# Moving copies and a mask of a recurrence to the turn of its block

## The chip, the cores and the metric

One Trainium2 chip; the program runs on all 8 cores at once, each core with its own engines: TensorE (PE), VectorE (DVE), ScalarE (ACT), GpSimd (POOL) and SyncE (SP), which issues DMAs. The metric is the device time in microseconds of the slowest core.

## The reference

A two-layer decoder on 16 batches of 128 tokens with 128 channels. After a first attention and a layer norm comes the part that matters here, a recurrence over the 128 tokens: each batch has a state matrix W that starts at its context, and each token changes it.

```python
def step(W, x_t):
    pre = jnp.einsum('boi,bi->bo', W, x_t)
    y_t = jax.nn.sigmoid(pre)
    dW = jnp.einsum('bo,bi->boi', y_t, x_t) - (y_t ** 2)[..., None] * W
    W_new = W + lr * dW
    return (W_new, y_t)
...
_, m_traj = lax.scan(step, W_init, jnp.swapaxes(X, 0, 1))
```

Its outputs y go, after a layer norm, through a sparse feed-forward layer, a windowed attention, a cross attention and a mixture of experts, each with a residual and a layer norm.

## The kernel before

Every core computes the first attention and the recurrence for all 16 batches; only the stages behind the recurrence are divided, two batches to a core. All 16 batches lie side by side in the free dimension, the 128 output channels on the partitions.

The recurrence never forms W. Since W changes by outer products, a token's `pre` is a sum over earlier tokens of a gram (x_s . x_t) times a coefficient of s, plus the start's share. The 128 steps are cut into NBLK = 16 blocks of C = 8 steps.

**A step** (s of block k): ACT takes the sigmoid of PN (L916, into YC), its square (L921) and a copy into the coefficients CF (L922). DVE runs a scan (L991) that gives the next PN, multiplies the grams of the block with y (L1003), decays and adds the rows of W (L983, L1015, L1019; here `W` is the name of a PSUM tile that holds the sums of the steps to come) and decays the coefficients (L983 on CF).

**The turn** from block k - 1 to k: PE transposes the coefficients (L835), ACT copies them to cTk (L910), PE multiplies them with the masked gram of the near block (L839, L840) and DVE adds t0 (L971, L972, L975), which frees the first sigmoid. Before that DVE makes t0 from rp (L962) and a reciprocal RA (L967).

**Far parts.** rp is a PSUM tile with the share of all blocks further back, for two blocks at a time. In odd blocks PE fills it: the start's share (L817, L818), 16 products of UT with the stored grams GF (L880), and a product of u of the last block with the masked gram gm (L884). In even blocks it adds one more product (L858). u comes from POOL (U, L771: coefficients times RA), is transposed by PE (`transpose_u`, L848), copied by ACT to uTk (L927) and sent to UT by a DMA on SP (L797).

**Near grams.** PE computes the grams of a block with the blocks behind it, `grams(k, j)` (L810) into gp[0] (384 columns) or gp[1] (256), ACT copies them to graw (L932), POOL multiplies them by `same`, which keeps the pairs of equal batch (the mask, L759 and L763, into gm). In the kernel before, a pair of grams is made in each even block: grams(k, 0) ahead of `transpose_u`, grams(k + 1, 1) behind it; both are copied and masked in steps 1 and 2 of that block. POOL also copies y to YT, in time order (L775). `keep_next` (L903) copies a band of stored grams into W for the next block, behind step 3; the stored grams reach GW by DMA.

**keep_clock** (L139): matmuls without use. In even blocks, 8 of them follow each sigmoid from step 3 on (`beside_steps`).

The order is written out by hand: each engine has its own list of instructions, in order, and each instruction waits for semaphores. A wait therefore holds all that follows on the same engine. `need(eng, sem, value)` is a wait that is left out for values of zero or less. `slot(k, j)` is an engine's part of block k, with j = k % 2.

Of the kernel before, what the change touches and what calls it, by code (L numbers as in the profile page):

```python
# [12 lines left out]
ALU = mybir.AluOpType  # L13
# [6 lines left out]
P = 128  # L20
# [18 lines left out]
C = 8  # L39
# [14 lines left out]
def need(eng, sem, value):  # L54

    if value <= 0:
        return
    eng.wait_ge(sem, value)


def decoder_program(nc, a, out):
    with ExitStack() as ctx:
# [472 lines left out]
        def recurrence(XTt, YT, more_loads):  # L535
# [23 lines left out]
            with ExitStack() as scope:  # L559
# [191 lines left out]
                @block.gpsimd  # L751
                def _(pool):
                    def slot(k, j):
                        if j == 0:


                            pool.wait_ge(gram_kept, k + 1)
                            need(pool, rp_ready, k // 2)
                            nc.gpsimd.tensor_tensor(gm[0][:], graw[0][:], same[:].unsqueeze(1).to_broadcast([P, 3, CB]),  # L759
                                                    ALU.mult).then_inc(masked_ready, 1)  # L760
                            pool.wait_ge(gram_kept, k + 2)
                            need(pool, rpb_ready, k // 2 + 1)
                            nc.gpsimd.tensor_tensor(gm[1][:], graw[1][:], same[:].unsqueeze(1).to_broadcast([P, 2, CB]),  # L763
                                                    ALU.mult).then_inc(masked_ready, 1)

                        if k < NBLK - 2:

                            pool.wait_ge(ra_ready, k + 1)
                            pool.wait_ge(cy_ready, C * k + C)
                            need(pool, ut_ready, k)  # L770
                            nc.gpsimd.tensor_tensor(U[:], coefs(j, slice(1, 1 + C)), RA[:].unsqueeze(1).to_broadcast([P, C, B]),  # L771
                                                    ALU.mult).then_inc(u_ready, 1)

                        pool.wait_ge(y_ready, C * k + C)
                        nc.gpsimd.tensor_copy(YT[:, C * k:C * k + C, :], fresh(j, slice(0, C))).then_inc(yt_ready, 1)  # L775

                    blocks(pool, slot)
# [27 lines left out]
                def _(pe):  # L805
# [14 lines left out]
                    w0x(slice(0, 2 * C)).then_inc(rpb_ready, 1)  # L820

# [6 lines left out]
                    def slot(k, j):  # L828
# [12 lines left out]
                        if j == 0:  # L841
                            grams(k, 0)

# [6 lines left out]
                        if j == 0:  # L850
                            if after_a_block:
                                transpose_u()
                            grams(k + 1, 1)
                            if after_a_block:
# [4 lines left out]
                                                 start=False, stop=True, skip_group_check=True).then_inc(rpb_ready, 1)  # L859

                                pe.wait_ge(rest_ready, RESTS * k + 1)
                                beside_steps(k, range(3, C))
# [27 lines left out]
                def _(act):  # L890
# [5 lines left out]

                    def keep_next(k, j):
# [7 lines left out]
                    def slot(k, j):  # L905
                        first_block = k == 0
                        if not first_block:

                            act.wait_ge(ct_ready, k)
                            nc.scalar.copy(cTk[:, 1 - j, :], ctp).then_inc(ct_kept, 1)  # L910
                        for s in range(C):

                            act.wait_ge(p_ready, C * k + s + 1)
                            if s == 0:
                                need(act, yt_ready, k - 1)
# [7 lines left out]
                            if s == 0 and 0 < k < NBLK - 1:  # L923
# [4 lines left out]
                            if j == 0 and s in (1, 2):  # L928

                                act.wait_ge(gram_ready, k + s)  # L930
                                need(act, masked_ready, k + s - 2)
                                nc.scalar.copy(graw[s - 1][:], gp[s - 1][:, 0:4 - s, :]).then_inc(gram_kept, 1)  # L932
                            if s == 3 and k + 1 < NBLK:
                                keep_next(k + 1, 1 - j)

                    blocks(act, slot)

# [868 lines left out]
```

## Time and profile before

| | us |
|---|---|
| median of 3 runs | 568.96 (568.02 to 569.52) |
| the profiled execution's own time | 567.91 |
| its span, slowest core (core 2) | 566.1 |
| of the span: ahead of the recurrence's first sigmoid | 261.9 |
| of the span: first sigmoid to last sigmoid of the recurrence | 159.0 |
| busy over the span: PE, DVE, ACT, POOL | 477.5, 415.5, 378.9, 143.5 |

The page of the profile gives busy times by engine; the views used here are the list of cores, the sums by stretch, the order of time of one stretch, the list of waits and the groups by line. Times of a row are microseconds from the span's start. A bracket at the end of a row is the idle time of that engine just before, with what ended it. The granted clock of TensorE is 1.0 at 2.4 GHz and 0.5 at 1.2 GHz. Matmuls of 32-bit floats have two records each.

### The profile page before, as it was taken

Reading aid. Unit: us, or ns where it says so; the run is one execution under the profiler, and the core shown is the slowest. Engines: PE = TensorE matmul, PEld = TensorE weight load, DVE = VectorE, ACT = ScalarE, POOL = GpSimd, SP = SyncE. Lnnn points to the kernel's source line nnn. Section 1 sums busy time; section 2 is a strip of 40 time slices with the busy share of each in tenths; the row PEclk is TensorE's granted clock in tenths of the full one; section 3 lists DMA queues with packets and bytes.
Section 4 is the critical chain, followed back from the end, with each engine's and each line's share of the span. In section 5 each row is a group of like instructions: output and inputs, shape, how many; then the busy total and the mean of one; then the engine's idle time right before and its main releaser. Section 6 shows DMA issues by size and latency. Waiting matters only on the chain. (4 is left out here: it accounts for less than half of the span.)

```text
span 566.1 us, 10335 instructions; the slowest of 8 cores (559.9 to 566.1 us)
## 1 busy us (share of the span) xinstructions
PE 477.5 (84%) x2515; PEld 371.4 (66%) x2515; DVE 415.5 (73%) x2014; ACT 378.9 (67%) x1376; POOL 143.5 (25%) x181
## 2 busy tenths in 40 slices
PE   5999999999999999862577977877779279898896
PEld 3777888888888887661365765766664146555794
DVE  1799888989899998465686787777767776353765
ACT  2699999999999999523554554555554537383762
POOL 0244334433443325131112012111103760000000
PEclk8899999999999999976575576566679669788999
DMA  8770000000000000254012112222000000000000
GB/s 173 203 224 1 1 1 2 1 2 0 2 0 2 1 2 1 61 186 116 5 45 85 45 46 79 64 56 89 0 2 1 0 2 0 1 1 1 1 1 11
DMA packets 9124, 21.44 MB, mean 38 GB/s; under 512 B 2508, under 2 KB 5384, under 8 KB 8296
## 3 DMA queue, kind: packets, MB, share of 16 engines
q1 hardware_dynamic: 8984, 20.25, 13.0%
q10 hardware_dynamic: 80, 0.52, 0.4%
q8 instruction: 21, 0.34, 0.3%
q14 instruction: 39, 0.32, 0.2%
HBM read 19.79 MB, written 0.19 MB: 35 GB/s over the span
## 5 line engine op out<-in xcount | busy, mean ns | idle before, releaser
L394 ACT ACTIVATE a_P<-a_E,a_least 128x128 f32<-128x128 f32 x256 | 99.9, 395 | 0.0
L241 POOL TENSOR_TENSOR a_P<-a_P,a_rl 128x512 f32<-128x512 f32 x64 | 66.7, 1042 | 122.4 <-DVE a_rl L485 122.4
L492 DVE CUSTOM_DVE_ANT_0 a_E<-a_sp,causal 128x128 f32<-128x128 f32 x256 | 58.0, 283 | 0.5 <-PE a_sp L146 0.5
L916 ACT ACTIVATE rec_YC<-rec_PN 128x32 f32<-128x32 f32 x128 | 29.8, 233 | 42.5 <-DVE rec_PN L991 26.9
L444 DVE TENSOR_TENSOR a_ZL<-a_zp,a_ZH 128x512 fp32r<-128x512 f32 x57 | 39.5, 692 | 17.7 <-ACT a_ZH L380 15.9
L139 PE MATMUL rec_np<-still 128*128 128x128 bf16 x344 | 34.7, 274 | 18.3 <-ACT rec_YC L916 17.9
L394 ACT ACTIVATION_READ_ACCUMULATOR a_P<-a_E,a_least 128x1 f32 x256 | 49.1, 192 | 0.0
L511 DVE TENSOR_TENSOR a_PTL<-a_tp,a_PTH 128x512 fp32r<-128x512 f32 x64 | 43.6, 682 | 3.2 <-ACT a_PTH L420 3.0
L139 PEld LDWEIGHTS rec_np<-still 128*128 128x128 bf16 x344 | 28.0, 124 | 25.2 <-issue 13.3
L523 DVE TENSOR_TENSOR a_OL<-a_op,a_OH 128x512 fp32r<-128x512 f32 x64 | 43.6, 681 | 1.0 <-ACT a_OH L426 1.0
L426 ACT CAST a_OH<-a_op 128x512 fp32r<-128x512 f32 x64 | 37.8, 590 | 6.0 <-PE a_op L146 3.1
L983 DVE SCALAR_TENSOR_TENSOR rec_CF<-rec_sq,rec_CF 128x16 f32<-128x16 f32 (+7 forms) x128 | 34.6, 270 | 7.2 <-ACT rec_sq L921 7.0
L329 PE MATMUL a_tp<-ident,a_P 128*128 128x128 f32 x256 | 38.5, 272 | 0.7 <-POOL a_P L241 0.7
L991 DVE TENSOR_TENSOR_SCAN rec_PN<-rec_YC,rec_W 128x64 f32<-128x64 f32 x112 | 31.5, 281 | 9.0 <-ACT rec_YC L916 8.9
L420 ACT CAST a_PTH<-a_tp 128x512 fp32r<-128x512 f32 x64 | 37.8, 591 | 0.3 <-PE a_tp L329 0.3
L329 PEld LDWEIGHTS a_tp<-ident,a_P 128*128 128x128 f32 x256 | 31.7, 141 | 9.3 <-POOL a_P L241 1.5
L880 PEld LDWEIGHTS rec_rp<-rec_GF,rec_UT 128*128 128x128 f32 x192 | 35.6, 287 | 0.0
L880 PE MATMUL rec_rp<-rec_GF,rec_UT 128*128 128x16 f32 x192 | 35.1, 331 | 0.0
L380 ACT CAST a_ZH<-a_zp 128x512 fp32r<-128x512 f32 x57 | 33.4, 586 | 1.5 <-PE a_zp L146 1.4
L921 ACT ACTIVATE rec_sq<-rec_YC 128x16 f32<-128x16 f32 x128 | 29.4, 230 | 4.1
L144 PE MATMUL a_op<-a_PTH,a_XSH 128*128 128x512 f32 x64 | 30.8, 481 | 0.3 <-DVE a_PTL L511 0.2
L771 POOL TENSOR_TENSOR rec_U<-rec_CF,rec_RA 128x128 f32<-128x128 f32 x14 | 6.4, 455 | 96.4 <-DVE rec_RA L967 96.4
(332 smaller groups left out, 1346.3 us busy)
## 6 DMA issues: line engine op xcount, KB each, us to landing
rec_GW<-gstore SPq DMA_DIRECT2D x15, 512.0 KB, 4.1
DWT<-in_dwT SPq DMA_DIRECT2D x1, 1664.0 KB, 9.7
GP<-in_gpT SPq DMA_DIRECT2D x1, 1664.0 KB, 10.9
UP<-in_upT SPq DMA_DIRECT2D x1, 1664.0 KB, 14.7
CTXT<-in_ctxT SPq DMA_DIRECT2D x1, 1024.0 KB, 8.8
XT<-in_xT SPq DMA_DIRECT2D x1, 768.0 KB, 11.2
rec_UT<-rec_uTk SPq DMA_DIRECT2D x12, 64.0 KB
CTXT<-in_wk ACTq DMA_DIRECT2D x1, 512.0 KB, 6.2
```

The costliest lines, as they stand in the source:

```text
L139: nc.tensor.matmul(bank_ap, still[:, 0:P], still[:, 0:columns], start=True, stop=True)
L241: nc.gpsimd.tensor_tensor(Pb[:, n % 3], Pb[:, n % 3], rl[:, n % 2, :].unsqueeze(2).to_broadcast([P, HU, S]), ALU.mult).then_inc(pn_ready, 1)
L329: ins = nc.tensor.transpose(tp[n % 2][:, h, :], Pb[:, n % 3, h, :], ident[:])
L394: ins = nc.scalar.activation(Pb[:, n % 3, h, :], Eb[:, n % 2, h, :], ACT.Exp, scale=-1.0, bias=least[:, n % 2, h:h + 1], accum_out=total[: ...
L420: nc.scalar.copy(PTH[:, n % 2], tp[n % 2][:]).then_inc(pth_ready, 1)
L426: nc.scalar.copy(OH[:, n // 4 % 2, :, n % 4, :], op[n % 2][:]).then_inc(oh_ready, 1)
L444: nc.vector.tensor_tensor(ZL[:, m // 4 % 2, m % 4], z_bank(m)[:], ZH[:, m // 4 % 2, m % 4].bitcast(F32), ALU.subtract).then_inc(zl_ready, 1)
L492: ins = nc.vector.tensor_tensor_reduce(Eb[:, n % 2, h, :], sp[n % 2][:, h, :], nmask[:], 1.0, MOST, ALU.add, ALU.min, accum_out=least[:, n ...
L511: nc.vector.tensor_tensor(PTL[:, n % 2], tp[n % 2][:], PTH[:, n % 2].bitcast(F32), ALU.subtract).then_inc(ptl_ready, 1)
L523: nc.vector.tensor_tensor(OL[:, n // 4 % 2, :, n % 4, :], op[n % 2][:], OH[:, n // 4 % 2, :, n % 4, :].bitcast(F32), ALU.subtract).then_in ...
L880: ins = nc.tensor.matmul(rp[:, b, :], UT[:, b, :], GF[:, C * k + C:C * k + 3 * C, b], start=False, stop=False, skip_group_check=True)
L983: decay = lambda to, src, m: nc.vector.scalar_tensor_tensor(to, square.to_broadcast([P, m, B]), 1.0, src, ALU.subtract, ALU.mult, reverse0 ...
```

## The change

- POOL: the two masks, both at the start of an even slot, become one `mask(g)` per slot, behind U; mask(0) stays ahead in slot 0. The copy of y to YT leaves POOL.
- PE: grams(0, 0) is made before the loop. In even slots the order becomes `transpose_u`, the product into rp, grams(k + 1, 1), grams(k + 2, 0), and the keep-clock matmuls start at step 4.
- ACT: the gram's copy and `keep_next` go to the end of a block, one gram a block (gram 0 behind step 1 of block 0); the copy of y to YT comes to ACT, behind the copy of the transposed coefficients; the copy of the transposed u goes from behind step 0 to behind step 1.

```diff
--- before.py
+++ after.py
@@ -750,19 +750,20 @@
                 @block.gpsimd
                 def _(pool):
+                    def mask(g):
+                        width = 3 - g % 2
+                        pool.wait_ge(gram_kept, g + 1)
+                        if g % 2 == 0:
+                            need(pool, rp_ready, g // 2)
+                        else:
+                            need(pool, rpb_ready, g // 2 + 1)
+                        nc.gpsimd.tensor_tensor(gm[g % 2][:], graw[g % 2][:], same[:].unsqueeze(1).to_broadcast([P, width, CB]),
+                                                ALU.mult).then_inc(masked_ready, 1)
                     def slot(k, j):
-                        if j == 0:
-                            pool.wait_ge(gram_kept, k + 1)
-                            need(pool, rp_ready, k // 2)
-                            nc.gpsimd.tensor_tensor(gm[0][:], graw[0][:], same[:].unsqueeze(1).to_broadcast([P, 3, CB]),
-                                                    ALU.mult).then_inc(masked_ready, 1)
-                            pool.wait_ge(gram_kept, k + 2)
-                            need(pool, rpb_ready, k // 2 + 1)
-                            nc.gpsimd.tensor_tensor(gm[1][:], graw[1][:], same[:].unsqueeze(1).to_broadcast([P, 2, CB]),
-                                                    ALU.mult).then_inc(masked_ready, 1)
+                        if k == 0:
+                            mask(0)
                         if k < NBLK - 2:
                             pool.wait_ge(ra_ready, k + 1)
@@ -770,9 +771,8 @@
                             need(pool, ut_ready, k)
                             nc.gpsimd.tensor_tensor(U[:], coefs(j, slice(1, 1 + C)), RA[:].unsqueeze(1).to_broadcast([P, C, B]),
                                                     ALU.mult).then_inc(u_ready, 1)
-                        pool.wait_ge(y_ready, C * k + C)
-                        nc.gpsimd.tensor_copy(YT[:, C * k:C * k + C, :], fresh(j, slice(0, C))).then_inc(yt_ready, 1)
+                        if k < NBLK - 2:
+                            mask(k + 1)
                     blocks(pool, slot)
@@ -818,6 +818,7 @@
                         return nc.tensor.matmul(rp[:], identR[:], W0X[1][:, :, t], start=False, stop=False, skip_group_check=True)
                     w0x(slice(0, 2 * C)).then_inc(rpb_ready, 1)
+                    grams(0, 0)
                     def beside_steps(k, steps):
                         for s in steps:
@@ -838,9 +839,6 @@
                             pe.wait_ge(ct_kept, k)
                             nc.tensor.matmul(np0, cTk[:, 1 - j, :], gm[1 - j][:, 0, 0:2 * B], start=True, stop=True).then_inc(near_ready, 1)
                             nc.tensor.matmul(np_rest, cTk[:, 1 - j, :], gm[1 - j][:, 0, 2 * B:], start=True, stop=True).then_inc(near_ready, 1)
-                        if j == 0:
-                            grams(k, 0)
                         def transpose_u():
                             pe.wait_ge(u_ready, k)
@@ -850,16 +848,19 @@
                         if j == 0:
                             if after_a_block:
                                 transpose_u()
-                            grams(k + 1, 1)
                             if after_a_block:
                                 pe.wait_ge(t0_ready, k)
                                 pe.wait_ge(ut_kept, k)
                                 nc.tensor.matmul(rp[:, :, C:2 * C], uTk[:, 1, :], gm[1][:, 1, :].rearrange("p (t b) -> p b t", b=B),
                                                  start=False, stop=True, skip_group_check=True).then_inc(rpb_ready, 1)
+                            grams(k + 1, 1)
+                            if k < NBLK - 2:
+                                grams(k + 2, 0)
+                            if after_a_block:
                                 pe.wait_ge(rest_ready, RESTS * k + 1)
-                                beside_steps(k, range(3, C))
+                                beside_steps(k, range(4, C))
                             return
                         if k == NBLK - 1:
@@ -894,6 +895,17 @@
                     nc.scalar.copy(W[0][:, 1:C, :, 2], gbp[:, 0:NEXT].rearrange("p (t b) -> p t b", b=B)).then_inc(next_ready, 1)
                     nc.scalar.copy(GB[:], gbp[:, NEXT:NG]).then_inc(gb_kept, 1)
+                    def keep_gram(g):
+                        act.wait_ge(gram_ready, g + 1)
+                        need(act, masked_ready, g - 1)
+                        nc.scalar.copy(graw[g % 2][:], gp[g % 2][:, 0:3 - g % 2, :]).then_inc(gram_kept, 1)
+                    def keep_y(k):
+                        act.wait_ge(y_ready, C * k + C)
+                        nc.scalar.copy(YT[:, C * k:C * k + C, :], fresh(k % 2, slice(0, C))).then_inc(yt_ready, 1)
                     def keep_next(k, j):
                         act.wait_ge(g_landed[k % GRING], landed_by(k))
@@ -908,11 +920,10 @@
                             act.wait_ge(ct_ready, k)
                             nc.scalar.copy(cTk[:, 1 - j, :], ctp).then_inc(ct_kept, 1)
+                            keep_y(k - 1)
                         for s in range(C):
                             act.wait_ge(p_ready, C * k + s + 1)
-                            if s == 0:
-                                need(act, yt_ready, k - 1)
                             nc.scalar.activation(YC[:, j, s, :, 2:4], PN[:, :, 3].unsqueeze(2).to_broadcast([P, B, 2]),
                                                  ACT.Sigmoid).then_inc(y_ready, 1)
@@ -920,20 +931,19 @@
                             need(act, fin_ready, C * k + s - 1)
                             nc.scalar.activation(sq[:, s % 2], YC[:, j, s, :, 2], ACT.Square, scale=LR ** 0.5).then_inc(sq_ready, 1)
                             nc.scalar.copy(CF[:, j, 1 + s, :], YC[:, j, s, :, 2]).then_inc(cy_ready, 1)
-                            if s == 0 and 0 < k < NBLK - 1:
+                            if s == 1 and 0 < k < NBLK - 1:
                                 act.wait_ge(ut_ready, k)
                                 need(act, ut_landed[1 - j], 8 * (k - 2 + j))
                                 nc.scalar.copy(uTk[:, 1 - j, :], utp[:]).then_inc(ut_kept, 1)
-                            if j == 0 and s in (1, 2):
-                                act.wait_ge(gram_ready, k + s)
-                                need(act, masked_ready, k + s - 2)
-                                nc.scalar.copy(graw[s - 1][:], gp[s - 1][:, 0:4 - s, :]).then_inc(gram_kept, 1)
-                            if s == 3 and k + 1 < NBLK:
-                                keep_next(k + 1, 1 - j)
+                            if s == 1 and k == 0:
+                                keep_gram(0)
+                        if k < NBLK - 1:
+                            keep_gram(k + 1)
+                            keep_next(k + 1, 1 - j)
                     blocks(act, slot)
+                    keep_y(NBLK - 1)
                 @block.vector
                 def _(dve):
```

## Rows read from the trace of the kernel before

All times are of one profiled execution. In the order of time a row has its start, its length, the engine, the line, what it writes and reads, and its shapes.

**Rows 1.** List of cores: span of each, mean granted clock of TensorE

```profile
core 1: 564.8 us, clock 0.839
core 2: 566.1 us, clock 0.841
```

**Rows 2.** Stretches, core 2: length; busy PE PEld DVE ACT POOL; clock; DMA

```profile
311.83:321.90 10.07, 9.62 (x44) 8.93 (x43) 7.12 (x49) 5.14 (x28) 0.80 (x2) 0.50 0.11 24
...
332.78:341.58 8.80, 7.48 (x42) 6.49 (x42) 7.08 (x49) 5.16 (x27) 0.80 (x2) 0.63 0.24 67
...
261.91:420.90 158.99, 119.70 (x691) 96.46 (x690) 121.60 (x761) 85.44 (x443) 24.98 (x45) 0.62 0.18 53
```

**Rows 3.** Order of time, core 2, block 7: start, us, engine; sigmoids 2, 4

```profile
334.38 0.23 ACT L916 ACTIVATE rec_YC<-rec_PN 128x32 f32<-128x32 f32 x1
...
336.27 0.23 ACT L916 ACTIVATE rec_YC<-rec_PN 128x32 f32<-128x32 f32 x1 [0.16 <-DVE rec_PN L991]
```

**Rows 4.** Order of time, core 2, block 8: sigmoids 0 to 2, idle

```profile
341.58 0.23 ACT L916 ACTIVATE rec_YC<-rec_PN 128x32 f32<-128x32 f32 x1 [1.08 <-DVE rec_PN L971]
341.58 1.54 PE L810 MATMUL rec_gp<-XTt 128*128 128x384 f32 x2
...
343.37 0.27 ACT L927 COPY rec_uTk<-rec_utp 128x128 f32<-128x128 f32 x1 [1.19 <-PE rec_utp L848]
...
344.42 0.23 ACT L916 ACTIVATE rec_YC<-rec_PN 128x32 f32<-128x32 f32 x1
```

**Rows 5.** Order of time, core 2, block 8: masks on POOL, sigmoid 4

```profile
344.60 1.00 POOL L759 TENSOR_TENSOR rec_gm<-rec_graw,rec_same 128x384 f32<-128x384 f32 x1 [3.57 <-ACT rec_graw L932]
...
344.69 0.95 DVE L983 SCALAR_TENSOR_TENSOR rec_CF<-rec_sq,rec_CF 128x32 f32<-128x32 f32 x1
...
345.55 0.72 POOL L763 TENSOR_TENSOR rec_gm<-rec_graw,rec_same 128x256 f32<-128x256 f32 x1
345.56 0.28 DVE L991 TENSOR_TENSOR_SCAN rec_PN<-rec_YC,rec_W 128x64 f32<-128x64 f32 x1
345.76 0.65 DVE L1003 TENSOR_TENSOR rec_gt<-rec_GW,rec_YC 128x64 f32<-128x64 f32 x1
...
347.20 0.23 ACT L916 ACTIVATE rec_YC<-rec_PN 128x32 f32<-128x32 f32 x1 [0.57 <-DVE rec_PN L991]
```

**Rows 6.** List of waits, recurrence, core 1, then 2: total us, times, longest

```profile
DVE rec_t L962 <- PE rec_rp L884: 1.4, 2, 0.9
...
DVE rec_t L962 <- PE rec_rp L884: 2.3, 3, 0.9
```

**Rows 7.** Order of time, core 2, turn from block 7 to block 8

```profile
338.80 0.23 ACT L916 ACTIVATE rec_YC<-rec_PN 128x32 f32<-128x32 f32 x1 [0.18 <-DVE rec_PN L991]
...
340.24 0.45 POOL L771 TENSOR_TENSOR rec_U<-rec_CF,rec_RA 128x128 f32<-128x128 f32 x1 [7.98 <-DVE rec_RA L967]
340.24 0.27 ACT L910 COPY rec_cTk<-rec_ctp 128x128 f32<-128x128 f32 x1 [0.84 <-PE rec_ctp L835]
...
341.36 0.18 DVE L971 TENSOR_TENSOR rec_PN<-rec_ctp,rec_t 128x16 f32<-128x16 f32 x1 [1.21 <-PE rec_ctp L839]
...
342.19 0.31 DVE L1003 TENSOR_TENSOR rec_gt<-rec_GW,rec_YC 128x96 f32<-128x96 f32 x1
```

**Rows 8.** Groups by line and shape, recurrence, core 2: busy us, mean ns

```profile
L932 ACT COPY rec_graw<-rec_gp 128x384 f32<-128x384 f32 x8 | 3.8, 473 | 0.0
...
L903 ACT COPY rec_W<-rec_GW 128x112 f32<-128x112 f32 x15 | 3.7, 247 | 0.0
```

**Rows 9.** Order of time, core 1: turn from block 2 to block 3

```profile
290.23 0.23 ACT L916 ACTIVATE rec_YC<-rec_PN 128x32 f32<-128x32 f32 x1
...
292.65 0.23 ACT L916 ACTIVATE rec_YC<-rec_PN 128x32 f32<-128x32 f32 x1 [0.85 <-DVE rec_PN L971]
```

**Rows 10.** Order of time, PE of core 2, end of block 4

```profile
306.33 3.91 PE L139 MATMUL rec_np<-still 128*128 128x128 bf16 x32 [0.22 <-ACT rec_YC L916]
310.03 0.42 PE L835 MATMUL rec_ctp<-ident,rec_CF 128*128 128x128 f32 x1
```

## The prediction

> **What bounds the kernel now.** The list of cores comes first: all eight run the same program, core 2 is the slowest with 566.1 us; core 1 has 564.8 and, as shown below, the least to gain [rows 1]. The change touches only the recurrence, so the next view is the sums by stretch: from the first sigmoid (L916) to the last it takes 158.99 us on core 2 [rows 2]. In that stretch no engine is full: DVE is busy 121.6 of 159 us, PE 119.7, ACT 85.4, POOL 25.0 [rows 2]. It is a chain, sigmoid on ACT, scan on DVE, next sigmoid, eight steps a block and then a turn (transpose of the coefficients, near product, add), sixteen times over. So I read the order of time and measure everything from one L916 to the next.
>
> The blocks are not alike. In block 7 (odd), steps 0 to 2 take 334.38 - 332.78 = 1.60 us and steps 2 to 4 take 336.27 - 334.38 = 1.89 [rows 2, 3]. In block 8 (even), the same steps take 344.42 - 341.58 = 2.84 and 347.20 - 344.42 = 2.78 [rows 4, 5]. Two causes stand in the rows:
> - The first 1.24 us: ACT sits idle 1.19 us ahead of its copy of u (L927) until PE has transposed u. PE had put the gram of 384 columns (L810, 1.54 us) in front of that transpose, and the next sigmoid is queued behind the copy [rows 4].
> - The other 0.89 us: two masks on POOL run in the middle of the steps (L759 1.00 us, L763 0.72). While each runs, one DVE instruction that reads two tiles in SBUF ends only with the mask: L983 on the coefficients takes 0.95 us, L1003 0.65, and the scan and the sigmoid stand behind them. The scan (L991), which reads W from PSUM and starts 0.01 us after the second mask, takes its usual 0.28 [rows 5].
>
> Odd blocks have a third state. Block 7 takes 8.80 us at a mean granted clock of 0.63, block 5 takes 10.07 at 0.50, that is 1.2 GHz throughout [rows 2]. There the 16 far products and L884 come so late that DVE's first instruction of the turn, L962, waits for PE. The list of waits has this 3 times on core 2 and 2 times on core 1, up to 0.9 us [rows 6]: so many odd blocks are slow there.
>
> **The change, part by part.**
>
> *Masks.* mask(k + 1) now stands right behind U(k) on POOL. In the turn into block 8, U runs from 340.24 to 340.69, so the wide mask would end near 341.69 and the narrow one near 341.4. DVE's next instruction with two SBUF tiles is L1003 at 342.19, 0.5 us after that; what comes before it (L971 at 341.36, then two adds and the scan) reads one operand from PSUM [rows 7]. If they behave as the scan did [rows 5], they are not held. So 0.89 us goes from each of the 7 even blocks 2 to 14. In block 0 mask(0) stays where it was, and only the second mask goes: 0.4. POOL has nothing behind the mask but the next U, a block later.
>
> *PE order.* In even blocks the transpose of u stands directly behind the near products, as in odd blocks. The next product into rp (L858) waits for u's copy, and the two grams stand behind L858 and the 32 keep-clock matmuls behind them. Who waits for the grams is ACT at the end of the block, see below.
>
> *Copy of u, one step later.* PE then has u transposed about 0.5 us after sigmoid 0, and ACT comes to the copy after step 1, near +1.1. No wait is left, and steps 0 to 2 fall to the 1.60 us of block 7: 1.24 us in each of 7 even blocks. The copy itself (0.27) fits: in block 7 it stood inside the same 1.60. In even blocks u's DMA on SP comes earlier than before (copy at +1.1 against 343.37 - 341.58 = +1.79), in fast odd blocks some 0.3 later, for a product two blocks on. In slow odd blocks the wait for u is hidden anyway, as PE's chain sets their 10.07.
>
> *Work moved to the turn on ACT.* At the end of a block: gram copy (0.47), then the copy into W (0.25) [rows 8]; after cTk's copy: y's 128x128 copy, unseen on ACT; the nearest row is cTk's own copy of that size, 0.27 [rows 7]. The cover: ACT idles 0.84 us ahead of cTk and the copies ask 0.72 or less; behind cTk it waits for L971, from 340.51 to 341.58, 1.07 us against 0.27 [rows 4, 7]. I take 0. If the cover were gone, it would be 0.99 us at each of 15 turns. The bound below nothing: none of these copies was on the path in odd blocks before, so nothing is gained there.
>
> The wait that is new is that for the gram, with cTk's copy and all of the next block queued behind it. In an even block L858 begins near +1.7, and even with 1.54 us for each gram the one needed is there at +3.9, against sigmoid 7 at +6.0. In an odd block the gram was made a block earlier.
>
> *Clock.* Eight of the 40 keep-clock matmuls of an even block go, but the string becomes closer: L858, grams and keep-clock matmuls run on without a gap from +1.7 to the turn, while the block is 2.1 us shorter. Two prices hang on the clock. (a) Even turn: on core 1, at the end of block 2, it took 292.65 - 290.23 = 2.42 us [rows 9]; in the turn from block 7 to 8, 341.58 - 338.80 = 2.78 [rows 4, 7]; and where the keep-clock string runs at 1.2 GHz it pushes the transpose back (32 matmuls take 3.91 us, L835 follows at 310.03) [rows 10], which puts the turn at about 3.0 by 0.2 us of delay. The new string ends later at 1.2 GHz, but it should bring the clock to 2.4 GHz before the turn in most blocks. Between a gain of 0.4 and a loss of 0.2 a turn I take 0.2 gained: 1.4 us over 7. (b) Odd blocks: those of 8.80 entered their far products at the high clock, for which the close string just ahead of them speaks. I take all six as 8.80: 10.07 - 8.80 = 1.27 each, 3.8 us on core 2 and 2.5 on core 1. If this cover is gone, it costs 1.27 for each of the six.
>
> The Trainium skill (TensorE: Matmul & The Clock Gate, "Loop structure matters more than you think") says that a PE which waits between its matmuls goes cold; taking eight keep-clock matmuls out and a wait for ACT in front of the grams speaks, by that rule, for slow odd blocks, which is rival A. The trace does not decide it: no run here shows this order.
>
> *Sum.* Core 2: 7 x (1.24 + 0.89) = 14.9; block 0 0.4; odd blocks 3.8; turns 1.4; together 20.5, so 566.1 - 20.5 = 545.6. Core 1: 14.9 + 0.4 + 2.5 + 1.4 = 19.2, so 564.8 - 19.2 = 545.6. The profiled execution took 567.91 us, 1.8 above its span; the median of the runs is 568.96, 2.9 above it. With that the median becomes **548.5 us**. The stages behind start earlier and are not changed.
>
> **The rivals.**
> - A, the far products stay at 1.2 GHz: the odd blocks take 10.07 in all six. Core 1 loses its 2.5 and pays 4 x 1.27 = 5.1 for the others: 545.6 + 7.6, median 556.1. For it: half of the odd blocks are so now, and eight matmuls go. Against: a closer string in a shorter block.
> - B, the masks hold DVE in the turn: L971 would wait from 341.36 until 341.69, 0.33 us at 7 turns; at the other 7 the narrow mask costs between 0.05 and 0.4 (the fast turn), say 0.2. Together 3.7: 552.2. Against: the scan beside L763.
> - C, it does not do what it says: u still comes late and ACT waits for it at step 1. 7 x 1.24 = 8.7 back: 557.2.
> - D, ACT's work at the turn lies on the path: 15 x 0.99 = 14.9 back: 563.4.
> - E, slower than before: the gram is late and ACT stands in front of cTk with the whole recurrence behind it. It decides from sigmoid 7 + 0.5, some +6.5, on; to eat 20.5 us the 15 turns must each lose 1.4, so grams near +7.9, 4 us later than worked out above. Then over 569.
>
> **How the numbers follow.** Chances: forecast 0.73, A 0.10, B 0.06, C 0.04, D 0.04, E 0.03. The forecast's own range: 544.7 if all 14 turns between such blocks took 2.42 (7 x 0.16 more for the even ones, 7 x 0.36 for the odd, 3.7 in all), 551.3 if each even turn lost 0.2 instead of winning it. With A and B the range is 544.7 to 556.5, which leaves out C, D and E, 0.11. A measurement of this kernel tells 0.3%, 1.7 us, from no change. Faster by more: all but E, 0.97; a third of E may fall within: 0.01; slower 0.02.
>
> **What would show it.** Right: steps 0 to 2 of even blocks 1.60, steps 2 to 4 1.89, no L983 or L1003 beyond 0.35 us outside block 0, no idle time ahead of L927 in even blocks, odd blocks near 8.8, the recurrence near 138 us on every core. Wrong: idle time of DVE for L884 at the odd turns (A), DVE's L971 or L972 stretched beside POOL (B), idle time of ACT ahead of L927 at step 1 (C), cTk's copy later than 1.44 us after sigmoid 7 without idle time ahead of it (D), idle time ahead of the gram copy (E).

## The result, and the profile after

| | before | after |
|---|---|---|
| median | 569.05 us (568.02 to 569.52) | 548.94 us (548.65 to 549.59) |
| ratio, 95% interval | | 0.9651 [0.9634, 0.9667] |
| the profiled execution's own time | 567.91 | 548.99 |
| its span, slowest core | 566.1 (core 2) | 547.2 (core 5) |
| recurrence, first to last sigmoid, mean of 8 cores | 158.26 (156.9 to 159.5) | 139.56 (138.7 to 140.1) |

Lines have moved in the kernel after: the sigmoid is L927 (was L916), u's copy L938, cTk's copy L922, the gram's copy L902, y's copy L907, the copy into W L915, the mask L761, the adds of the turn L981, L982 and L985, the scan L1001, L1013 was L1003, L993 was L983. Recurrence and step times in the tables are worked out from the starts of the sigmoids. Below, the medians of e4, e8 and f11 each include one execution in which the cores of one die show a lower granted clock; their ratios leave it out.

List of cores of the kernel after, as [rows 1]:

```profile
core 1: 544.4 us, clock 0.863
core 2: 546.7 us, clock 0.860
...
core 5: 547.2 us, clock 0.859
```

Stretches of core 2 after, as [rows 2] (length; busy PE, PEld, DVE, ACT, POOL; clock; DMA): blocks 5, 7 and 8 and the whole recurrence.

```profile
307.86:316.66 8.80, 6.10 (x42) 5.03 (x42) 7.07 (x49) 5.83 (x29) 1.52 (x3) 0.74 0.24 69
325.28:334.08 8.80, 6.10 (x43) 5.03 (x42) 7.07 (x49) 5.84 (x30) 1.52 (x3) 0.72 0.23 67
334.08:342.64 8.56, 6.77 (x47) 4.93 (x47) 7.03 (x50) 5.75 (x29) 1.05 (x3) 0.69 0.24 72
262.88:402.87 139.99, 103.02 (x635) 81.00 (x634) 112.13 (x761) 91.01 (x457) 18.94 (x29) 0.64 0.20 61
```

The recurrence of this core is 158.99 - 139.99 = 19.0 us shorter. Block 5, the slow odd block of before (10.07), takes 8.80, and block 8 takes 8.56 us where it took 11.11 from sigmoid to sigmoid. DVE lost 9.5 us of busy time with the same 761 instructions. By the lengths of the instructions, 8.6 us of it are the two groups that were held beside the masks: the decay of 32 coefficient columns (16 instructions, 8.8 us before and 3.4 after) and the product with 64 gram columns (16, 7.1 and 4.0). Order of time, core 2 after, from block 7 into block 8, as [rows 3 to 5, 7]:

```profile
325.83 3.20 PE L881 MATMUL rec_rp<-rec_GF,rec_UT 128*128 128x16 f32 x28
...
331.29 0.23 ACT L927 ACTIVATE rec_YC<-rec_PN 128x32 f32<-128x32 f32 x1 [0.19 <-DVE rec_PN L1001]
...
331.80 0.47 ACT L902 COPY rec_graw<-rec_gp 128x384 f32<-128x384 f32 x1
...
332.17 0.26 ACT L915 COPY rec_W<-rec_GW 128x112 f32<-128x112 f32 x1
...
332.22 0.47 PE L836 MATMUL rec_ctp<-ident,rec_CF 128*128 128x128 f32 x1 [2.25 <-DVE rec_CF L993]
...
332.73 0.27 ACT L922 COPY rec_cTk<-rec_ctp 128x128 f32<-128x128 f32 x1 [0.30 <-PE rec_ctp L836]
332.89 0.42 ACT L907 COPY YT<-rec_YC 128x128 f32<-128x128 f32 x1
...
333.14 1.00 POOL L761 TENSOR_TENSOR rec_gm<-rec_graw,rec_same 128x384 f32<-128x384 f32 x1
...
333.56 0.72 PE L841 MATMUL rec_np<-rec_gm,rec_cTk 128*128 128x96 f32 x2
...
333.85 0.19 DVE L981 TENSOR_TENSOR rec_PN<-rec_ctp,rec_t 128x16 f32<-128x16 f32 x1 [1.20 <-PE rec_ctp L840]
...
333.95 0.19 DVE L982 TENSOR_TENSOR rec_W<-rec_ctp,rec_t 128x32 f32<-128x32 f32 x1
...
334.08 0.23 ACT L927 ACTIVATE rec_YC<-rec_PN 128x32 f32<-128x32 f32 x1 [0.76 <-DVE rec_PN L981]
334.32 0.27 DVE L985 TENSOR_TENSOR rec_W<-rec_np,rec_t 128x96 f32<-128x96 f32 x1 [0.18 <-PE rec_np L841]
...
334.80 0.23 ACT L927 ACTIVATE rec_YC<-rec_PN 128x32 f32<-128x32 f32 x1
...
335.31 0.26 ACT L938 COPY rec_uTk<-rec_utp 128x128 f32<-128x128 f32 x1
...
335.81 0.23 ACT L927 ACTIVATE rec_YC<-rec_PN 128x32 f32<-128x32 f32 x1 [0.25 <-DVE rec_PN L1001]
...
337.70 0.23 ACT L927 ACTIVATE rec_YC<-rec_PN 128x32 f32<-128x32 f32 x1 [0.32 <-DVE rec_PN L1001]
```

Four things are to be seen. u's copy (L938) has no idle time ahead of it, where it had 1.19 us [rows 4]. The mask lies in the turn, and L981 and L982 beside it take 0.19 us each. ACT's three copies of the turn leave 0.30 us idle ahead of cTk and 0.76 ahead of the sigmoid: the cover has shrunk from 0.84 and 1.08 [rows 4, 7] but holds. And steps 0 to 2 take 335.81 - 334.08 = 1.73 us, not 1.60, because the second near product (L841) takes 0.72 us and DVE's L985 waits 0.18 for it.

List of waits, core 2 after, as [rows 6] (total us, times, longest):

```profile
DVE rec_PN L981 <- PE rec_ctp L840: 17.2, 15, 1.6
...
ACT rec_cTk L922 <- PE rec_ctp L836: 5.7, 15, 0.9
...
DVE rec_W L985 <- PE rec_np L841: 1.6, 9, 0.2
```

The wait of DVE for the last product into rp, 2.3 us in [rows 6], has no entry any more: no odd block is slow.

### The profile page after: what moved, and what is told of

It reads as the page before. It is cut to its first block and busy times, and to the rows that moved or that the text cites. A ratio compares the mean times of both kernels' runs of the same rounds, so it can differ in the third digit from the quotient of the medians.

```text
span 547.2 us, 10207 instructions; the slowest of 8 cores (542.0 to 547.2 us)
## 1 busy us (share of the span) xinstructions
PE 458.0 (84%) x2459; PEld 354.7 (65%) x2459; DVE 405.5 (74%) x2014; ACT 384.6 (70%) x1392; POOL 136.9 (25%) x164
## 5 line engine op out<-in xcount | busy, mean ns | idle before, releaser
L927 ACT ACTIVATE rec_YC<-rec_PN 128x32 f32<-128x32 f32 x128 | 29.8, 233 | 38.9 <-DVE rec_PN L1001 27.7
L993 DVE SCALAR_TENSOR_TENSOR rec_CF<-rec_sq,rec_CF 128x16 f32<-128x16 f32 (+7 forms) x128 | 29.0, 226 | 7.3 <-ACT rec_sq L932 7.1
L1001 DVE TENSOR_TENSOR_SCAN rec_PN<-rec_YC,rec_W 128x64 f32<-128x64 f32 x112 | 31.3, 280 | 2.2 <-ACT rec_YC L927 2.2
L139 PEld LDWEIGHTS rec_np<-still 128*128 128x128 bf16 x288 | 25.5, 130 | 8.9 <-issue 4.4
L1125 POOL TENSOR_TENSOR rstd<-rstd,half 128x4 f32<-128x4 f32 (+1 forms) x8 | 7.1, 890 | 88.9 <-DVE rstd L1581 64.1
L139 PE MATMUL rec_np<-still 128*128 128x128 bf16 x288 | 27.5, 277 | 1.8 <-ACT rec_YC L927 1.2
L144 PE MATMUL a_sp<-a_ZH,a_XH 128*128 128x512 f32 x64 | 25.4, 397 | 0.7 <-DVE a_ZL L444 0.7
```

The source lines that it names most:

```text
L139: nc.tensor.matmul(bank_ap, still[:, 0:P], still[:, 0:columns], start=True, stop=True)
L144: nc.tensor.matmul(out_ap, lh, rh, start=start, stop=False)
```

## The experiments

All edits start from the kernel after. "Recurrence" is the mean over the eight cores of the profiled execution; the kernel after has 139.56. Times are medians, with the ratio to the kernel before, which ran beside each.

**Order on PE, and the place of u's copy.** The change took away the wait for u in two ways at once. e1_gram_first puts the gram of 384 columns back ahead of u's transpose (ACT's wait for its gram changes with it):

```diff
                         if j == 0:
+                            if k < NBLK - 2:
+                                grams(k + 2, 0)
                             if after_a_block:
                                 transpose_u()
...
                             grams(k + 1, 1)
-                            if k < NBLK - 2:
-                                grams(k + 2, 0)
```

> The changed kernel, but in even blocks the gram of 384 columns stands ahead of the transpose of u again; the copy of u stays behind step 1. Theory Q (the wait of ACT for u is a queue on PE; what counts is only when u is there against when ACT comes to the copy): u is transposed near +1.75 us after sigmoid 0, ACT comes near +1.1, so ACT idles about 0.65 ahead of the copy, sigmoid 2 comes near +1.96 instead of +1.74, 0.2 us in each of 7 even blocks: 1.5 us, about 550.5. Rival O (the order on PE alone carries the gain, the later place of the copy nothing): the whole 1.1 us of each even block comes back, 7.7 us, about 556.6.

Measured: 549.93 us, 0.9695 [0.9651, 0.9739], recurrence 139.57: nothing lost. Order of time, core 5, block 8 (u's copy is L938 there too):

```profile
332.21 1.54 PE L810 MATMUL rec_gp<-XTt 128*128 128x384 f32 x2
332.21 0.23 ACT L927 ACTIVATE rec_YC<-rec_PN 128x32 f32<-128x32 f32 x1 [0.76 <-DVE rec_PN L981]
...
332.94 0.23 ACT L927 ACTIVATE rec_YC<-rec_PN 128x32 f32<-128x32 f32 x1
333.54 0.42 PE L846 MATMUL rec_utp<-ident,rec_U 128*128 128x128 f32 x1
...
334.00 0.27 ACT L938 COPY rec_uTk<-rec_utp 128x128 f32<-128x128 f32 x1 [0.46 <-PE rec_utp L846]
334.16 0.24 ACT L927 ACTIVATE rec_YC<-rec_PN 128x32 f32<-128x32 f32 x1
```

ACT does wait here, 0.46 us at step 1, and sigmoid 2 comes 0.2 us later (step 1 takes 1.22 instead of 1.01). But step 2 takes 0.76 instead of 0.97, so it is regained at once: DVE sets that step, and it did not stand still with ACT. The loss of 1.5 us that theory Q worked out did not come. e2_copy_step0 undoes the other half:

```diff
-                            if s == 1 and 0 < k < NBLK - 1:
+                            if s == 0 and 0 < k < NBLK - 1:
```

> The changed kernel, but the copy of u is behind step 0 again; the order on PE stays. Theory Q: u is transposed near +0.5, ACT comes to it near +0.6, no or next to no idle time; steps 0 to 2 stay at 1.74, within 0.7 us of 548.9. Rival L (the later place of the copy carries the gain): ACT idles again, up to 1.1 us in each of 7 even blocks, up to 556.6.

Measured: 549.65 us, 0.9676 [0.9648, 0.9705], recurrence 138.61: nothing lost here either. The recurrence is even 0.95 us shorter, nearly all of it in the even turns (2.46 us in the mean against 2.59, times 7); 7 of their 56 take more than 2.5 us, where 21 do in the kernel after. So the later place of the copy, a part of the change, gained nothing beside the new order on PE; whether it cost these 0.95 us is not shown by one execution, and the time (549.65) does not show it. e3_both makes both edits, and the wait of before is back:

> The changed kernel with both undone: the gram of 384 columns ahead of the transpose of u and the copy behind step 0. Theory Q: steps 0 to 2 of even blocks are back at 2.84 us, 7 x 1.1 = 7.7 us, about 556.6, with about 1.2 us of idle time of ACT ahead of each of these copies. If the sum of the first two were the sum of this one, the two edits would be independent; theory Q says that either one alone takes nearly all of the wait.

Measured: 560.83 us, 0.9876 [0.9842, 0.9910], recurrence 149.13. Order of time, core 5, block 8:

```profile
340.28 1.54 PE L810 MATMUL rec_gp<-XTt 128*128 128x384 f32 x2
340.28 0.23 ACT L927 ACTIVATE rec_YC<-rec_PN 128x32 f32<-128x32 f32 x1 [0.76 <-DVE rec_PN L981]
...
342.07 0.27 ACT L938 COPY rec_uTk<-rec_utp 128x128 f32<-128x128 f32 x1 [1.19 <-PE rec_utp L846]
342.23 0.23 ACT L927 ACTIVATE rec_YC<-rec_PN 128x32 f32<-128x32 f32 x1
```

The same 1.19 us as [rows 4] stand ahead of the copy. So either half alone takes the wait away, and the two together are worth 9.6 us of recurrence: 7 x 0.69 = 4.8 from steps 0 to 2 of even blocks (2.43 against 1.74), 6 x 0.55 = 3.3 from odd blocks (mean 9.47 against 8.92, 23 of 48 of them slow again) and 7 x 0.2 = 1.4 from even turns (2.79 against 2.59). About half of the price is thus paid in the clock, not in the wait: by the granted clock at a block's first sigmoid, all 23 slow odd blocks here were entered at 1.2 GHz, and all 25 others at 2.4. The median rose by 11.9 us, 2 more than the recurrence; the profiled execution (558.60 us) lies 9.6 above that of the kernel after, as its recurrence does, so the rest lies between executions.

**Masks and ACT's copies.** e4_mask_mid leaves everything as it is but lets the mask start only after sigmoid 1 of the block:

```diff
                         if k < NBLK - 2:
+                            pool.wait_ge(y_ready, C * (k + 1) + 2)
                             mask(k + 1)
```

> The changed kernel, but each mask waits on POOL until sigmoid 1 of the block is out, so that it runs in the middle of the steps; all copies on ACT stay at the turn. Theory S (a DVE instruction with two SBUF inputs stands still while POOL's mask reads SBUF): L1013 or L993 is stretched to the end of each mask, steps 1 to 3 grow by 0.4 to 0.7 us in each of 14 blocks, 5.6 to 9.8 us, 554.5 to 558.7; instructions with an operand in PSUM keep their length. Rival T (the 0.89 us came from ACT's gram copies between the sigmoids): no change, 548.9.

Measured: 555.08 us, 0.9774 [0.9744, 0.9803], recurrence 144.52, 5.0 more. Order of time, core 5, block 8 (lines behind the edit are one higher):

```profile
336.54 0.99 POOL L761 TENSOR_TENSOR rec_gm<-rec_graw,rec_same 128x384 f32<-128x384 f32 x1 [1.93 <-ACT rec_YC L928]
...
336.84 0.72 DVE L994 SCALAR_TENSOR_TENSOR rec_CF<-rec_sq,rec_CF 128x16 f32<-128x16 f32 x1
337.49 0.27 DVE L1002 TENSOR_TENSOR_SCAN rec_PN<-rec_YC,rec_W 128x64 f32<-128x64 f32 x1
...
337.79 0.23 ACT L928 ACTIVATE rec_YC<-rec_PN 128x32 f32<-128x32 f32 x1 [0.80 <-DVE rec_PN L1002]
```

The decay of 16 coefficients takes 0.72 us beside the mask, as in [rows 5], against 0.17 in the kernel after, and step 1 grows from 1.01 to 1.56 in even blocks and to 1.30 in odd ones (narrow mask): 7 x 0.55 + 7 x 0.28 = 5.8, of which the even turns give 7 x 0.12 = 0.8 back (2.47 against 2.59). It is the place of the mask that costs, not its length. Rival T, that ACT's gram copies were the price, is out: they did not move. e5_act_mid takes the two copies of ACT out of the turn again:

```diff
+                            if s == 3 and k < NBLK - 1:
+                                keep_next(k + 1, 1 - j)
+                            if s == 4 and k < NBLK - 1:
+                                keep_gram(k + 1)
-                        if k < NBLK - 1:
-                            keep_gram(k + 1)
-                            keep_next(k + 1, 1 - j)
```

> The changed kernel, but ACT's copies leave the turn: the copy into W stands behind step 3 and the gram's copy behind step 4; masks stay behind U on POOL. Theory S: nothing, within 1 us of 548.9 (each of the copies fits into its step, ACT is at most 0.9 us busy in a step of 0.88 to 0.92). Rival T (ACT's copies between the sigmoids were the cost): 0.3 to 0.4 us in each of 15 blocks, 4.5 to 6 us, 553.5 to 555.

Measured: 549.54 us, 0.9675 [0.9656, 0.9695], recurrence 139.73, no difference. e6_y_pool gives y's copy back to POOL, behind the mask, and ACT's first sigmoid of a block waits for it again:

```diff
                             mask(k + 1)
+                        pool.wait_ge(y_ready, C * k + C)
+                        nc.gpsimd.tensor_copy(YT[:, C * k:C * k + C, :], fresh(j, slice(0, C))).then_inc(yt_ready, 1)
...
-                            keep_y(k - 1)
```

> The changed kernel, but the copy of y to YT is on POOL again, behind the mask. By the rows of before, where L983 kept its length beside such a copy, nothing changes: within 0.7 us of 548.9. Rival (a DVE instruction with two SBUF inputs is held by POOL's copy too): POOL's copy now runs 0.4 us from about 1.1 to 1.5 us after U begins, just ahead of the first product of the block; at most 0.2 us at 14 blocks, 2.8 us.

Measured: 549.36 us, 0.9676 [0.9657, 0.9695], recurrence 139.68. None of the three copies is on the path at either place; the cover that the prediction named holds.

**The keep-clock matmuls.** e7_no_keep takes all of them out, e8_keep3 has the string start at step 3 again:

```diff
-                                beside_steps(k, range(4, C))
+                                beside_steps(k, range(C, C))
```

> The changed kernel without the keep-clock matmuls in the even blocks (they compute nothing that is used). Theory K (the close string of grams and keep-clock matmuls brings the clock to 2.4 GHz for the turn and for the far products of the odd block): the odd blocks 3 to 13 go to 10.07 us, 6 x 1.27 = 7.6, and the even turns to 2.78, 7 x 0.18 = 1.3; together about 8.9, 557.8, at a granted clock of 0.5 nearly throughout the recurrence. Rival (the shorter block alone, or the grams, keep the clock up): within 1 us of 548.9.

Measured: 560.00 us, 0.9871 [0.9850, 0.9891], recurrence 147.26, 7.7 more. All 48 odd blocks from block 3 on are slow, 10.03 us in the mean. Stretch of core 5, block 7 (columns as above):

```profile
326.96:337.04 10.08, 9.63 (x44) 8.94 (x43) 7.03 (x49) 5.85 (x30) 0.96 (x2) 0.50 0.06 20
```

and its far products in the order of time:

```profile
328.40 5.99 PE L881 MATMUL rec_rp<-rec_GF,rec_UT 128*128 128x16 f32 x28
```

The 28 records take 5.99 us instead of the 3.20 of the kernel after. So the string in the even block pays in the next block: it is what brings the far products to 2.4 GHz, and PE's own load there does not, although it is busy 9.63 of 10.08 us.

> The changed kernel with eight more keep-clock matmuls in each even block, from step 3 as before (they compute nothing that is used). Theory K: the odd blocks are at the high clock already, so nothing is won there; the string ends later where it starts at 1.2 GHz, so the even turn may lose up to 0.3 us: between -0.5 and +2 us of 548.9. Rival (taking out step 3's matmuls is part of what the change won by freeing the turn): +0.4 us a turn, 2.8 us.

Measured: 550.85 us, 0.9696 [0.9673, 0.9720], recurrence 140.19. Eight more matmuls an even block bring nothing to odd blocks (8.92) and 0.1 us to each even turn as a loss (2.68 against 2.59, at worst 3.48).

**Can the odd turn be had at 2.4 GHz?** In the kernel after, PE is idle for 2.25 us ahead of the transpose of the coefficients at an odd turn, and that transpose takes 0.47 us; at the end of block 8 it takes 0.33 behind the string. But the clock had fallen before PE stood idle. Stretches of core 2 after, from the start of block 7 (columns as above):

```profile
325.28:328.90 3.62, 3.62 (x36) 3.62 (x35) 3.61 (x27) 2.55 (x14) 0.17 (x1) 1.00 0.00 0
328.90:329.90 1.00, 1.00 (x4) 0.26 (x3) 1.00 (x10) 0.68 (x4) 0.00 (x0) 0.65 0.00 0
329.90:331.00 1.10, 0.07 (x1) 0.00 (x0) 1.06 (x9) 0.81 (x5) 0.00 (x0) 0.50 0.41 86
```

The mean clock of 0.65 in the second stretch means that it fell there, with PE busy for all of it and for all of the block until then (3.62 of 3.62 us). In 30 of the 48 odd blocks the clock falls earlier still, among the far products, and in all 48 it is down by the turn. All 48 odd turns take 2.78 or 2.79 us, the fast even ones 2.41. f9_keep_odd fills the gap of odd blocks with 24 useless matmuls (and has u's copy behind step 0, as e2):

```diff
                                          start=False, stop=True, skip_group_check=True).then_inc(rp_ready, 1)
+                        pe.wait_ge(rest_ready, RESTS * k + 1)
+                        beside_steps(k, range(5, C))
```

> The changed kernel with the copy of u behind step 0, and keep-clock matmuls (they compute nothing that is used) behind steps 5 to 7 of odd blocks as well. Theory K says that a turn costs 2.42 us where TensorE runs at 2.4 GHz and 2.79 where it runs at 1.2, and that steps 0 to 2 take 1.60 instead of 1.74 behind a fast turn. Odd turns stand at 2.79 in all runs so far. If these three groups are enough to bring the clock up before the odd turn, 7 x (0.37 + 0.14) = 3.6 us go, about 545; but they come only after some 3 us of far products with 16 columns each, so I expect a fast turn in about one of three: 1 us, 547.5. Rival (the odd turn is not set by the clock): 0.

Measured: 557.32 us, 0.9810 [0.9787, 0.9832], recurrence 143.03 (138.1 to 147.2): a loss, which neither theory had. Odd turns go from 2.41 to 5.50 us. Order of time, core 0, end of block 9 (lines behind the edits are two higher):

```profile
346.69 2.75 PE L139 MATMUL rec_np<-still 128*128 128x128 bf16 x24
349.23 0.42 PE L836 MATMUL rec_ctp<-ident,rec_CF 128*128 128x128 f32 x1
...
349.69 0.27 ACT L924 COPY rec_cTk<-rec_ctp 128x128 f32<-128x128 f32 x1 [3.01 <-PE rec_ctp L836]
```

In this block, at 1.2 GHz throughout, the far products came late; the added string then stands in front of the transpose for 2.75 us, and ACT waits 3.01. The 8 odd blocks that were entered at 1.2 GHz have turns of 4.8 to 5.5 us. Where the clock is high, blocks of 8.40 to 8.55 us do come. f10_keep_far1 and f11_keep_far2 add one or two matmuls behind each far product from the fifth on to f9:

```diff
                                 if b == 2:
                                     transpose_u()
+                                if b == 4:
+                                    pe.wait_ge(rest_ready, RESTS * k + 1)
+                                if b >= 4:
+                                    keep_clock(np1[:], 1, D)
```

> As the last one, and one keep-clock matmul of 128 columns behind each far product from the fifth on. Theory K: TensorE stays at 2.4 GHz from the even turn through the far products to the odd turn; odd turns 2.42, steps 0 to 2 of even blocks 1.60, even turns 2.42: up to 7 x (0.37 + 0.14 + 0.1) = 4.3 us, 544.6. Rival P (the far products get longer by the inserted matmuls and become the bound): where the clock is at 1.2 GHz the odd block grows from 10.07 by 12 x 0.11 = 1.3; with all of them so 6 x 2.5 = 15 us, 564.

> As the last one with two keep-clock matmuls behind each far product. Theory K: if one each leaves some odd turns slow, two bring more of them to 2.42, at no cost as long as the far products end before sigmoid 7 (16 x 0.19 + 24 x 0.06 = 4.5 us from the block's start): 544 to 546. Rival P: the clock falls in some blocks all the same, and those grow by 2.6 us each: up to 570.

Measured: 558.54 us, 0.9835 [0.9806, 0.9865], and 559.86 us, 0.9850 [0.9821, 0.9880], recurrence 146.57 and 144.62 (the latter from 136.2 to 152.1 by core). In the latter odd turns take 2.41 or 2.42 us in 34 of the 48 blocks and 6.05 to 7.40 in the other 14. What stayed open was which of the two additions makes the long ones. g12_far2_only has the two matmuls behind each far product, without the string of 24 and with u's copy behind step 1:

> The changed kernel with two useless matmuls behind each far product from the fifth on, and with no others added (the copy of u stays behind step 1, no string behind rp in odd blocks). In the kernels before this one the odd block got a string of 24 as well, and odd turns of 5 to 7 us came. Theory Q: it is the string of 24 behind the last product into rp that stands in front of the coefficient transpose; without it the turn stays short, and the far products run at the high clock as they do in the changed kernel. Then odd turns fall to 2.4 to 2.8 us, odd blocks to 8.5 to 8.9, even blocks to 8.5 to 8.8, the recurrence to 136.5 to 139.5 and the time to 546 to 549. Theory R: any useless matmul in an odd block adds to the queue of an engine that is already full there; at 1.2 GHz each of the 24 takes 0.12 us, so an odd block grows by up to 2.4 us where the clock falls. Then odd blocks come to 9.3 to 11, the recurrence to 142 to 152 and the time to 553 to 562.

Measured: 548.37 us (546.87 to 550.23), 0.9650 [0.9628, 0.9672], recurrence 138.04 (137.0 to 140.0). 33 of the 48 odd turns from block 3 on fall to between 2.41 and 2.5 us, the longest is 3.53; odd blocks take 8.67 in the mean. So it was the string of 24, as the rows of f9 show it in front of the transpose. The copy's place, the other difference to f11, does not make long odd turns by itself: in e2 all 48 take 2.78 to 2.80. Stretches of core 4, blocks 7 and (nearly) 9:

```profile
320.69:329.12 8.43, 6.70 (x67) 5.57 (x66) 7.08 (x50) 5.83 (x30) 1.03 (x3) 0.99 0.24 71
338.00:346.49 8.49, 6.47 (x65) 5.50 (x64) 6.96 (x48) 5.60 (x30) 0.98 (x2) 0.97 0.25 73
```

These blocks run at a clock of 0.99 and 0.97, where block 7 of the kernel after had 0.72; over all 48 odd blocks the mean is 0.95 against 0.68. By the recurrence this kernel is 1.5 us shorter than the kernel after; by the time (0.6 us, inside both intervals) it can't be told from it.

The same run settles step 0. Order of time, core 4, turns into block 4 and into block 10 (these lines are up to four higher):

```profile
294.49 0.44 PE L841 MATMUL rec_np<-rec_gm,rec_cTk 128*128 128x96 f32 x2
...
294.97 0.27 DVE L989 TENSOR_TENSOR rec_W<-rec_np,rec_t 128x96 f32<-128x96 f32 x1
...
345.99 0.69 PE L841 MATMUL rec_np<-rec_gm,rec_cTk 128*128 128x96 f32 x2
...
346.72 0.27 DVE L989 TENSOR_TENSOR rec_W<-rec_np,rec_t 128x96 f32<-128x96 f32 x1 [0.17 <-PE rec_np L841]
```

Both turns took 2.41 us. With the second near product at 0.44 us, step 0 of the block takes 0.58; with 0.69, DVE waits 0.17 and it takes 0.72.

## Why the prediction came out

The forecast was 548.5 us, measured 548.94. By its terms, on core 2 (us):

| term | forecast | measured |
|---|---|---|
| steps 0 to 2, 7 even blocks | 8.7 | 7.69 |
| steps 2 to 4, 7 even blocks | 6.2 | 6.16 |
| block 0 | 0.4 | 0.39 |
| odd blocks 3 to 13 | 3.8 | 3.40 |
| even turns | 1.4 | 1.46 |
| last block | 0 | -0.10 |
| recurrence | 20.5 | 19.0 |

- **Masks**: right, in size and in mechanism. L981 and L982 take 0.19 us beside the mask, and e4 shows the hold where the mask meets a DVE instruction with two tiles in SBUF. Rival B did not come. The Trainium skill (SBUF — State Buffer, "Who interferes with whom") has the rule: a DVE instruction with two SBUF inputs contends with one of GpSimd that reads SBUF; one with at most a single SBUF input, outside the 2-port modes, does not. The trace agrees for the masks, by these numbers.
- **Wait for u**: the mechanism was right, the size was off, and this is the step that missed: "steps 0 to 2 fall to the 1.60 us of block 7". They fell to 1.74 in the mean of all even blocks, 7 x 0.14 = 1.0 us less gain. Block 7 was the wrong measure: it is entered from an even block, behind the keep-clock string, an even block from an odd one, where the clock has fallen before the turn and the near products run at 1.2 GHz. Step 0 then waits for the second of them, a wait that lay hidden under the longer one before. The two causes named for this gain, PE's order and the later copy, turned out to be alternatives (e1, e2), not both needed. Rival C did not come.
- **ACT's copies**: taken as 0, measured as 0 (e5, e6); rivals D and E did not come. y's copy takes 0.42 us instead of the estimated 0.27, and 0.76 us are still idle behind it.
- **Even turns**: 0.2 each was a choice between bounds, and 2.59 against 2.82 in the mean bears it out. It is a mixture: 2.41 or 2.42 where the string of 32 was short enough (2.73 us in block 8), 2.58 to 3.08 in 21 of the 56, where more of it ran at 1.2 GHz (3.60 us in block 12, turn 3.05) and it stood in front of the transpose; on this core these are blocks 2, 12 and 14.
- **Odd blocks**: none of 48 is slow, where 21 were, and the mechanism named for it is borne out. All 21 slow odd blocks of before were entered at 1.2 GHz and all 27 others at 2.4; in the kernel after all 48 are entered at 2.4. e7 shows that it is the string ahead that does this; rival A did not come. On core 2 they gave 3.4 and not 3.8 us: of the three odd blocks of 10.07, block 13 fell to 8.89 and block 9 to 9.11 only, since its step 5 takes 1.15 us instead of 0.85 in both kernels, which a slow block had hidden. The Trainium skill (TensorE: Matmul & The Clock Gate, "Loop structure matters more than you think") says that a PE which waits long between matmuls goes cold; by that rule the new wait ahead of the grams spoke for rival A. The trace has this wait (PE idle 1.22 us ahead of L855 in block 8), yet the clock rises behind it, in the string; and in block 7 it falls while PE is busy without a gap, so here the wait is not what decides.
- **Span and time**: two errors cancelled. The span of the slowest core came to 547.2, 1.6 above the 545.6 worked out, and the median stands 1.7 above that span where 2.9 was carried over from before. The first sigmoid of the recurrence differs by 6 to 7 us between the cores of one execution in both kernels, and what follows the last sigmoid takes between 142.6 and 145.2 us (145.2 on core 2 before, 143.8 after), so which core ends last, and by how much the median exceeds one span, is not a property of the change. That the forecast came within 0.4 us is luck in this part; its terms were off by 1.5. Two bounds of the range are slightly off their own sums: 7 x 0.16 and 7 x 0.36 make 3.6 and not 3.7, and rival A adds up to 556.1 and not 556.5; neither bears on the result.

## What to carry to other kernels

When a wait is removed, size the gain by a stretch that is entered in the same way, with the same work and the same clock just ahead of it; a neighbour that looks alike in its own steps may have been entered from a better place. Move an instruction that holds another engine to where that engine's instructions read at most one operand from SBUF: the same mask costs 0.55 us in one place and nothing in another. Filler matmuls pay only while what is queued behind them is not yet due; put them between products that have slack, not in front of the one that the chain waits for.

## What the runs showed that was not expected

- POOL's copy of y reads SBUF and did not hold DVE in the one kind of overlap that its trace has. Order of time of the kernel before, core 2, the turn into block 15:

```profile
412.47 0.40 POOL L775 COPY YT<-rec_YC 128x128 f32<-128x128 f32 x1 [4.06 <-ACT rec_YC L916]
412.76 0.29 DVE L983 SCALAR_TENSOR_TENSOR rec_CF<-rec_sq,rec_CF 128x128 f32<-128x128 f32 x1 [0.44 <-ACT rec_sq L921]
```

  The decay of 128 coefficients reads two tiles in SBUF and begins 0.11 us before the copy ends, yet takes its usual 0.29 (0.292 in the mean of 16); beside a mask such an instruction ends only with it [rows 5]. By the rule cited above it would have been held for those 0.11 us. All 16 such overlaps of that trace are of 0.11 or 0.12 us at the copy's end; a copy that overlaps such an instruction for longer was not seen, so no more than this is shown.
- A busy PE did not keep its clock, and more work made the same block shorter. In e7 PE is busy for 9.63 of 10.08 us of an odd block and its clock stays at 0.50; in the kernel after, with the string in the block before, the clock falls in the middle of block 7 under a PE without a gap, and the block takes 8.80; in g12, with two useless matmuls behind each far product and the string in the block before, the clock is 0.99 and the block takes 8.43. Inside the far products it falls in 30 of 48 odd blocks of the kernel after, and in 1 of 48 of g12.
- The same 24 useless matmuls can gain 0.4 us or cost 2.7 at one turn, depending on the clock at which the block was entered and on when it fell; the mean over cores hides that, the range over cores shows it (138.1 to 147.2 us of recurrence).
- Steps 5 to 6 of blocks 4, 9 and 14 take 1.14 to 1.18 us instead of 0.85 on every core, before and after. The cause was not looked for.
